# Transformer front end on one core: set-up stage and query stage written as one stage, token block by token block, and the output bias moved into the last-key product

## The chip, the cores and the metric

One core of a Trainium2 chip runs one program per launch. Five engines work side by side, each through its own list of instructions in order: PE (matmul, with its weight loads as a second row, PEld), DVE (vector), ACT (scalar and tables), POOL (GpSimd) and SP, which here only issues DMAs. They meet only through semaphores, and at the end of every stage (`nc.Block()`) all five wait for one another. The metric is the device time of one execution in microseconds (us).

## The reference

`x` is 128 batches of 32 tokens of 256 features, 4096 tokens in all; `ctx` has 257 keys per batch. Three layers follow each other: cross-attention with 16 heads, a state-space layer, and a mixture of 16 experts. Only the first is touched:

```python
x_n = layernorm(x)                                  # mean and variance over the 256 features
Q, K, V = x_n @ Wq + bq, ctx @ Wk + bk, ctx @ Wv + bv
attn = softmax(where(mask, Q @ K.T / 4, -inf))      # per head, 257 keys
x = x + (attn @ V) @ Wo + bo
```

## The kernel before

Tokens lie on partitions: `x_tok` holds 32 tiles of 128 tokens by 256 features, and a block is 4 tiles (512 tokens, `BLK`), so there are `NB` = 8 blocks. To keep fp32 precision a matmul is done as three (`split_matmul`): each operand is a high part, rounded to the type that TensorE reads fast, and a low part, the rest; lines 80 to 82 are these three products.

The stages are `set_up`, `queries`, `attention`, `recurrent`, `moe`, with a meeting of all engines between each two.

**set_up.** SP loads `x` in four pieces of 1 MB (L191). ACT issues the loads of the three weights, the mask, `Wo` and the biases (L198 to L203) and then copies each weight to its high part `wh` (L206); POOL builds the constant tiles and takes the low parts `wl` (L230). DVE takes the statistics of each tile (L263, L241), then the mask and a few constants.

**queries.** ACT takes the square root of all 32 tiles' variances (L115) and DVE the reciprocal (L110). Then for each block `n`: DVE normalises 4 tiles into `xn` (L136), PE transposes them into the PSUM banks `tp` (L147), ACT copies the high part (L155), DVE takes the low part (L162), PE multiplies by `Wq` in 12 products (L80 to L82), and ACT adds the bias and writes `q` (L341). There is one `xn`, so DVE normalises a block only when PE has transposed the one before.

Key 256, the last of each batch, is handled apart. Its values for all batches are one product into `vp` ("last values"), whose second half is `b_v @ Wo`. DVE spreads `vp` over heads into `v_blk` (four instructions, L393) and adds the second half to `b_o` (L398). Eight `values_out` steps (PE L322, ACT's copy L347) multiply `v_blk` by `Wo`; SP stores each in four DMAs (L371) to `vw` in HBM, where `attention` fetches it tile by tile. All eight stand behind the queries of block 0 in PE's and ACT's lists, with two buffers `vw_sb`. POOL adds `b_o` to all of `x_tok`, a block at a time (L414).

SP loads the first two pairs of context (`ctx_raw`, L365) ahead of the stores.

**attention.** 64 pairs of batches. For pair 0, ACT first copies the high part of its context (L624), POOL takes the low part (L666), and only then can PE start on the keys. Per two pairs PE closes with `p_blk`ᵀ times `vw`, the last key's product: 64 of its 128 rows are used, the others were set to zero once.

Of the kernel before, what the change touches and what calls it, by code (L numbers as in the profile page):

```python
# [119 lines left out]
class NormStage:  # L120

    def __init__(self, nc, m, c, xn, tp, xTh, xTl):
        self.nc, self.c, self.xn, self.tp, self.xTh, self.xTl = nc, c, xn, tp, xTh, xTl
        self.xn_ready, self.tp_ready = m.sem("xn_ready"), m.sem("tp_ready")
        self.hi_ready, self.lo_ready = m.sem("hi_ready"), m.sem("lo_ready")

    def normalise(self, dve, n):
        c = self.c
        wait(dve, self.tp_ready, n)
        for t in range(TPB):
            ti = n * TPB + t
            last = self.nc.vector.tensor_scalar(  # L136
                self.xn[:, t * DM:(t + 1) * DM], c["x_tok"][:, bass.ds(ti, 1), :].rearrange("p a d -> p (a d)"),
                c["mv"][:, bass.ds(ti, 1), 0], c["rstd"][:, bass.ds(ti, 1)], ALU.subtract, ALU.mult)
        last.then_inc(self.xn_ready, 1)

    def transposes(self, pe, n):
        pe.wait_ge(self.xn_ready, n + 1)
        wait(pe, self.hi_ready, n * CH)
        wait(pe, self.lo_ready, n * CH)
        for ci in range(CH):
            for t in range(TPB):
                last = self.nc.tensor.transpose(self.tp[ci][:, t * P:(t + 1) * P],  # L147
                                                self.xn[:, t * DM + ci * P:t * DM + (ci + 1) * P],
                                                self.c["ident"][:, :])
        last.then_inc(self.tp_ready, 1)  # L150

    def high(self, act, n):
        for ci in range(CH):
            act.wait_ge(self.tp_ready, n + 1)
            self.nc.scalar.activation(self.xTh[:, ci, bass.ds(n * BLK, BLK)], self.tp[ci][:, :], ACT.Copy  # L155
                                      ).then_inc(self.hi_ready, 1)

    def low(self, dve, n):
        for ci in range(CH):
            cols = bass.ds(n * BLK, BLK)  # L160
            dve.wait_ge(self.hi_ready, n * CH + ci + 1)
            self.nc.vector.tensor_tensor(self.xTl[:, ci, cols], self.tp[ci][:, :],  # L162
                                         self.xTh[:, ci, cols].bitcast(F32), ALU.subtract
                                         ).then_inc(self.lo_ready, 1)

    def ready(self, pe, n):
        pe.wait_ge(self.lo_ready, (n + 1) * CH)

def set_up(nc, a, c):

    with ExitStack() as ctx:
# [1610 lines left out]
```

## Time and profile before

| | us |
|---|---|
| median of 3 executions (1645.56 to 1646.75) | 1646.61 |
| the profiled execution | 1645.27 |
| its span, first to last instruction | 1643.6 |
| first instruction of ACT in `queries` | 26.25 |
| first transposes of PE | 29.63 |
| first product of PE in `attention` | 87.33 |

Over the whole span PE is busy 94% of the time, DVE 68%, ACT 50%, POOL 45%. The mean hides the beginning: the 40 slices of the page show PE at 2 tenths in the first slice of 41 us and 8 tenths in the second, then 9 or more.

A timeline row gives the start, the duration, the engine and line, the operation with the tile that it writes and those that it reads, how many instructions are merged into the row, and in brackets the idle time of the engine before it with what ended that idle time.

### The profile page before, as it was taken

The page shows a single profiled execution, that of the slowest core. Times are in us where ns is not written, and L with a number is a line of the kernel's source. Part 1 is how long each engine was busy: PE and PEld are TensorE (multiplying, and loading weights), DVE is VectorE, ACT ScalarE, POOL GpSimd, SP SyncE. Part 2 cuts the span into 40 slices and gives each one's busy share as a digit, 9 for nine tenths or more (in the row PEclk, how much of TensorE's full clock was granted, in tenths as well). Part 3 has the DMA queues.
Part 4 walks back from the last instruction along what each step waited for, and adds up shares of the span by engine and source line. Part 5 has one row for each costly group of instructions (what it writes and reads, how often), then busy time and mean ns, then how long its engine had stood idle before and what let it go on. Part 6 is the DMA issues. An engine that isn't in the chain of part 4 may idle for free. (4 is left out here: it accounts for less than half of the span.)

```text
span 1643.6 us, 47062 instructions
## 1 busy us (share of the span) xinstructions
PE 1546.1 (94%) x15440; PEld 1331.8 (81%) x15440; DVE 1118.3 (68%) x3951; ACT 823.6 (50%) x1995; POOL 738.7 (45%) x728
## 2 busy tenths in 40 slices
PE   2889999999999999999969988989999999999998
PEld 2678888888888888888758777877888888888887
DVE  6457777777777777777779887378655555565555
ACT  2466666666666666666556720742233333333332
POOL 1466666666666666666510326233233323333322
PEclk9999999999999999999989989999999999999999
DMA  5211111111111111111010000000000000000003
GB/s 163 51 55 43 54 52 44 53 43 53 54 42 53 46 50 54 42 53 51 8 46 1 1 1 20 11 20 1 20 10 10 19 10 10 10 10 19 0 0 102
DMA packets 38926, 56.91 MB, mean 35 GB/s; under 512 B 5664, under 2 KB 20000, under 8 KB 38880
## 3 DMA queue, kind: packets, MB, share of 16 engines
q1 hardware_dynamic: 37216, 55.01, 11.4%
q10 hardware_dynamic: 1664, 1.31, 0.3%
q8 instruction: 26, 0.43, 0.1%
q14 instruction: 20, 0.16, 0.0%
HBM read 50.02 MB, written 6.29 MB: 34 GB/s over the span
## 5 line engine op out<-in xcount | busy, mean ns | idle before, releaser
L1502 POOL TENSOR_TENSOR ex_h_lo<-ex_h,ex_h_hi 128x512 fp32r<-128x512 f32 x128 | 168.7, 1318 | 380.1 <-ACT ex_h_hi L1434 380.1
L632 ACT ACTIVATE at_prob<-at_prob,at_least 128x257 f32<-128x257 f32 x512 | 255.7, 501 | 151.1 <-DVE at_least L732 146.3
L672 POOL TENSOR_TENSOR at_prob<-at_prob,at_inv 128x514 f32<-128x514 f32 x256 | 261.8, 1044 | 66.4 <-DVE at_inv L740 66.4
L1568 DVE SCALAR_TENSOR_TENSOR g_x_tok<-ex_yp,e_weight,g_x_tok 128x256 f32 (+1 forms) x512 | 211.9, 477 | 104.3 <-PE ex_yp L82 104.3
L666 POOL TENSOR_TENSOR at_ctx_lo<-c_ctx_raw,at_ctx_hi 128x1028 fp32r<-128x1028 f32 x64 | 153.4, 2397 | 213.2 <-ACT at_ctx_hi L624 213.2
L732 DVE CUSTOM_DVE_ANT_0 at_prob<-at_sc,c_mask_add 128x257 f32<-128x257 f32 x512 | 194.5, 422 | 0.4 <-issue 0.4
L1434 ACT ACTIVATE ex_h_hi<-ex_h 128x512 fp32r<-128x512 f32 x128 | 80.8, 632 | 188.5 <-DVE ex_h L1561 188.5
L80 PE MATMUL at_pj<-at_ctx_hi,c_wh 128*128 128x258 f32 (+1 forms) x512 | 158.6, 310 | 5.2 <-POOL at_ctx_lo L666 4.9
L80 PE MATMUL at_pj<-c_wh,at_ctx_hi 128*128 128x256 f32 x512 | 162.5, 317 | 0.0
L80 PE MATMUL ex_yp<-ex_w_hi,ex_h_hi 128*128 128x256 f32 x544 | 154.3, 284 | 3.6 <-issue 2.7
L81 PE MATMUL ex_yp<-ex_w_hi,ex_h_lo 128*128 128x256 f32 x544 | 154.0, 283 | 0.0
L82 PE MATMUL ex_yp<-ex_w_lo,ex_h_hi 128*128 128x256 f32 x544 | 154.0, 283 | 0.0
L81 PE MATMUL at_pj<-at_ctx_hi,c_wl 128*128 128x258 f32 (+1 forms) x512 | 145.6, 284 | 0.0
L82 PE MATMUL at_pj<-at_ctx_lo,c_wh 128*128 128x258 f32 (+1 forms) x512 | 144.8, 283 | 0.0
L81 PE MATMUL at_pj<-c_wh,at_ctx_lo 128*128 128x256 f32 x512 | 144.2, 282 | 0.0
L82 PE MATMUL at_pj<-c_wl,at_ctx_hi 128*128 128x256 f32 x512 | 143.7, 281 | 0.0
L539 PE MATMUL at_sc<-g_ident,at_prob 128*128 128x128 f32 x1024 | 128.3, 275 | 2.9 <-POOL at_prob L672 2.9
L720 DVE COPY at_v_sb<-at_pj 128x512 f32<-128x512 f32 x128 | 88.2, 689 | 55.9 <-PE at_pj L82 55.9
L539 PEld LDWEIGHTS at_sc<-g_ident,at_prob 128*128 128x128 f32 x1024 | 114.3, 141 | 12.4 <-issue 5.6
L80 PEld LDWEIGHTS at_pj<-c_wh,at_ctx_hi 128*128 128x128 f32 x512 | 96.4, 188 | 30.9 <-issue 25.1
L638 ACT ACTIVATE at_pT<-at_sc 128x512 f32<-128x512 f32 x128 | 76.6, 598 | 77.1 <-PE at_sc L539 75.9
L80 PEld LDWEIGHTS ex_yp<-ex_w_hi,ex_h_hi 128*128 128x128 f32 x544 | 103.8, 191 | 9.4 <-issue 4.6
(243 smaller groups left out, 3990.5 us busy)
## 6 DMA issues: line engine op xcount, KB each, us to landing
c_ctx_raw<-in_ctxT SPq DMA_DIRECT2D x64, 514.0 KB, 3.9
e_w_raw<-in_w_exp SPq DMA_DIRECT2D x17, 384.0 KB, 3.0
g_x_tok<-in_x SPq DMA_DIRECT2D x4, 1024.0 KB, 12.9
out<-g_x_tok SPq DMA_DIRECT2D x8, 512.0 KB, 3.0
vw<-q_vw_sb SPq DMA_DIRECT2D x32, 64.0 KB, 1.7
at_vw<-vw SPq DMA_DIRECT2D x128, 16.0 KB, 1.6
rec_conv<-in_W_in SPq DMA_DIRECT2D x2, 512.0 KB, 4.3
r_w_out<-in_W_out SPq DMA_DIRECT2D x1, 512.0 KB, 4.3
```

Of the source, the lines that this page charges most:

```text
L80: nc.tensor.matmul(out, lhs[0], rhs[0], start=start, stop=False, **kw)
L81: nc.tensor.matmul(out, lhs[1], rhs[0], start=False, stop=False, **kw)
L82: return nc.tensor.matmul(out, lhs[0], rhs[1], start=False, stop=stop, **kw)
L539: last = nc.tensor.transpose(sc[2 * b + kt][:, i * P:(i + 1) * P], prob[:, b, i, kt * P:(kt + 1) * P], c["ident"][:, :])
L632: nc.scalar.activation(prob[:, b, g, :], prob[:, b, g, :], ACT.Exp, bias=least[b][:, g:g + 1], scale=-1.0, accum_out=total[b][:, g:g + 1]) ...
L666: nc.gpsimd.tensor_tensor(ctx_lo[par][:, :, :], ctx_raw[par][:, :, :], ctx_hi[par][:, :, :].bitcast(F32), ALU.subtract).then_inc(S["ctx_lo ...
L672: nc.gpsimd.tensor_tensor(prob[:, b, 2 * h:2 * h + 2, :], prob[:, b, 2 * h:2 * h + 2, :], inv[b][:, 2 * h:2 * h + 2].unsqueeze(2).to_broad ...
L720: nc.vector.tensor_copy(v_sb[par][:, b, :, :], pj[b][:, :].rearrange("p (k n) -> p k n", k=2)).then_inc(S[f"v{b}_ready"], 1)
L732: nc.vector.tensor_tensor_reduce(out=prob[:, b, g, :], in0=sc[g][:, 0:KEYS], in1=c["mask_add"][:, :], scale=-SCALE, scalar=-NEG, op0=ALU.a ...
L1434: nc.scalar.activation(h_hi[slot][:, :], h[ipar][:, :], ACT.Copy).then_inc(S["h_hi_ready"], 1)
L1502: nc.gpsimd.tensor_tensor(h_lo[slot][:, :], h[ipar][:, :], h_hi[slot][:, :].bitcast(F32), ALU.subtract).then_inc(S["h_lo_ready"], 1)
L1568: last = nc.vector.scalar_tensor_tensor(out=xt, in0=yp[ipar][:, t, :], scalar=c["weight"][:, bass.ds(ti, 1), bass.ds(e, 1)].rearrange("p a ...
```

## The change

`set_up`, `queries` and their helper class are replaced by one stage, `front`; `attention` gets its first context ready-made.

- `x` is loaded in 8 pieces, one per block, and statistics, square root, reciprocal and normalisation are done per block (`statistics`, `deviation`, `normalise`). There are two `xn` and two pairs of transposed tiles. PE's order is: transposes of block `n + 1`, queries of block `n`.
- ACT issues mask, last keys, Wv, Wq, `b_v`, `Wo` first, then loads the table for the square root with a dummy, then issues the rest. It now rounds the last keys (`last_hi`) and copies the last values out of PSUM (`v_flat`).
- POOL takes over from DVE the low part of the last keys, `b_wide` and the four `v_blk` products. It no longer adds `b_o` to `x_tok`.
- `values_out` is spread out behind the queries of blocks 2 to 6, the last one ahead of block 7's queries, with four buffers.
- The context of pair 0 is split in `front`, and a dummy loads the table for exp there. The mask arithmetic comes last on DVE.
- Row 64 of `p_blk` is set to one and row 64 of `vw` to the output bias, so that the last-key product adds the bias.

```diff
+        W_ORDER = (2, 0, 1)
+        VALUES_AFTER = ((), (), (0, 1), (2,), (3,), (4,), (5, 6), ())
...
+            transposes(0)
+            last_values()
+            for n in range(NB):
+                if n + 1 < NB:
+                    transposes(n + 1)
+                if n == NB - 1:
+                    values_out(NB - 1)
+                block_of_queries(n)
+                for i in VALUES_AFTER[n]:
+                    values_out(i)
...
+            act.wait_ge(S["last_in"], 16)
+            nc.scalar.activation(last_hi[:, :, :], last_raw[:, :, :], ACT.Copy).then_inc(S["last_hi_ready"], 1)
+            weight_high(W_ORDER[0])
+            deviation(0)
+            weight_high(W_ORDER[1])
+            high(0)
+            deviation(1)
+            act.wait_ge(S["v_ready"], 1)
+            nc.scalar.activation(v_flat[:, :, :].rearrange("p o b -> p (o b)"), vp[:, 0:DM], ACT.Copy
+                                 ).then_inc(S["v_flat_ready"], 1)
+            act.wait_ge(S["b_in"], 48)
+            for n in range(NB):
+                if n + 1 < NB:
+                    high(n + 1)
+                if n + 2 < NB:
+                    deviation(n + 2)
...
+            statistics(0)
+            normalise(0)
+            statistics(1)
+            for n in range(NB):
+                low(n)
+                if n + 1 < NB:
+                    normalise(n + 1)
+                if n == 0:
+                    dve.wait_ge(S["v_flat_ready"], 1)
+                    dve.wait_ge(S["b_in"], 48)
+                    nc.vector.tensor_tensor(c["b_o"][:, :], vp[:, DM:], c["b_o"][:, :], ALU.add).then_inc(S["b_o_ready"], 1)
+                if n + 2 < NB:
+                    statistics(n + 2)
...
+            pool.memset(p_blk[64:65, :], 1.0).then_inc(S["p_zero"], 1)
+            pool.wait_ge(S["p_zero"], 3)
+            pool.tensor_copy(vw[64:65, :], c["b_o"][64:65, :]).then_inc(S["p_zero"], 1)
```

In DVE's list, the end of `set_up` and the start of `queries` before (ahead of these rows stand the statistics of all 32 tiles):

```order
L249 RECIPROCAL set_keep<-set_keep 128x1
L250 TENSOR_SCALAR set_keep<-set_keep 128x1
L251 TENSOR_SCALAR c_mask_add<-c_mask_add,set_keep 128x257
L253 TENSOR_REDUCE c_query_of<-g_ident 128x32
L255 TENSOR_REDUCE c_batch_rows<-set_fours 64x2
L257 TENSOR_REDUCE c_odd_even<-c_head_rows 128x2
L241 BN_AGGR g_mv<-set_stats 128x2 x8
L173 UNCONDITIONAL_BRANCH
L376 UNCONDITIONAL_BRANCH
L108 TENSOR_SCALAR q_ve<-g_mv 128x32
L110 RECIPROCAL g_rstd<-q_sd 128x32
L136 TENSOR_SCALAR q_xn<-g_x_tok,g_mv,g_rstd 128x256 x4
```

and DVE's list now, from the first statistics on (tiles of the new stage begin with `f_`):

```order
L358 BN_STATS f_stats<-g_x_tok 128x6 x4
L361 BN_AGGR g_mv<-f_stats 128x2 x4
L367 RECIPROCAL g_rstd<-f_sd 128x4
L372 TENSOR_SCALAR f_xn<-g_x_tok,g_mv,g_rstd 128x256 x4
L358 BN_STATS f_stats<-g_x_tok 128x6 x4
L361 BN_AGGR g_mv<-f_stats 128x2 x4
L379 TENSOR_TENSOR f_xTl<-f_tp,f_xTh 128x512 x2
L367 RECIPROCAL g_rstd<-f_sd 128x4
L372 TENSOR_SCALAR f_xn<-g_x_tok,g_mv,g_rstd 128x256 x4
L399 TENSOR_TENSOR c_b_o<-f_vp,c_b_o 128x256
```

The first normalisation (`f_xn`) stands behind the statistics of 4 tiles; it stood behind those of 32 tiles, the mask and a meeting of the engines.

In POOL's list, from the weights' low parts to the end of `queries`, before:

```order
L230 TENSOR_TENSOR c_wl<-set_w_raw,c_wh 128x512 x3
L173 UNCONDITIONAL_BRANCH
L408 UNCONDITIONAL_BRANCH
L411 UNCONDITIONAL_BRANCH
L411 ISA
L414 ISA
L414 TENSOR_TENSOR g_x_tok<-g_x_tok,c_b_o 128x1024
```

and now:

```order
L329 TENSOR_TENSOR f_last_lo<-f_last_raw,f_last_hi 128x256
L325 TENSOR_TENSOR c_wl<-f_w_raw,c_wh 128x512 x2
L334 COPY f_b_wide<-c_b_v 128x256
L340 TENSOR_TENSOR f_v_blk<-f_v_flat,c_head_rows 128x64x8 x4
L325 TENSOR_TENSOR c_wl<-f_w_raw,c_wh 128x512
L347 TENSOR_TENSOR c_ctx_lo<-c_ctx_raw,c_ctx_hi 128x1028
```

The loop of eight additions over `x_tok` is gone, and the four `v_blk` products and the first context's low part have come in.

In ACT's list at the end of the stage, before (the last two rows are `attention`'s):

```order
L341 ACTIVATE c_q<-q_qp,c_b_qk 128x512 x2
L274 UNCONDITIONAL_BRANCH
L650 UNCONDITIONAL_BRANCH
L624 ACTIVATE at_ctx_hi<-c_ctx_raw 128x1028
L618 ACTIVATE at_k<-at_pj,c_b_qk 128x258
```

and now:

```order
L264 ACTIVATE c_q<-f_qp,c_b_qk 128x512 x2
L270 ACTIVATE f_vw_sb<-f_wp 128x512 x3
L294 ACTIVATE c_ctx_hi<-c_ctx_raw 128x1028
L296 ACT_TABLE_LOAD
L296 ACTIVATE f_warm<-f_eps 128x1
L264 ACTIVATE c_q<-f_qp,c_b_qk 128x512 x2
L122 UNCONDITIONAL_BRANCH
L644 UNCONDITIONAL_BRANCH
L612 ACTIVATE at_k<-at_pj,c_b_qk 128x258
```

The last three copies of `values_out`, the context's high part and a table load now stand ahead of the last block's bias.

## Rows read from the trace of the kernel before

**Rows 1.** Busy time in a stretch: length, engines' busy us, PEclk, DMA share, GB/s.

```profile
0.00:88.00 88.00, 47.78 (x243) 36.80 (x244) 44.10 (x131) 30.11 (x47) 28.10 (x30) 0.94 0.34 100
```

**Rows 2.** Loads and statistics: timeline, and one group of DMA issues (to landing).

```profile
1.35 0.60 ACTq L198 DMA_DIRECT2D set_w_raw<-in_Wk  x1
...
set_w_raw<-in_Wk ACTq DMA_DIRECT2D x1, 256.0 KB, 6.9
...
7.25 2.71 DVE L263 BATCH_NORM_STATS2 set_stats<-g_x_tok 128x6 f32<-128x256 f32 x8 [7.25 <-DMA g_x_tok<-in_x]
...
12.94 2.71 DVE L263 BATCH_NORM_STATS2 set_stats<-g_x_tok 128x6 f32<-128x256 f32 x8 [2.98 <-DMA g_x_tok<-in_x]
15.57 0.62 DVE L241 BATCH_NORM_AGGREGATE g_mv<-set_stats 128x2 f32<-128x6 f32 x8
```

**Rows 3.** First block of `queries`: timeline.

```profile
26.25 1.28 ACT L115 ACT_TABLE_LOAD   x1 [15.78 <-PEq L173]
...
27.80 0.35 DVE L110 RECIPROCAL g_rstd<-q_sd 128x32 f32<-128x32 f32 x1 [1.33 <-ACT q_sd L115]
28.19 1.38 DVE L136 TENSOR_SCALAR q_xn<-g_x_tok,g_mv,g_rstd 128x256 f32<-128x256 f32 x4
...
29.63 1.97 PE L147 MATMUL q_tp<-g_ident,q_xn 128*128 128x128 f32 x8 [29.63 <-DVE q_xn L136]
...
35.65 1.81 PE L147 MATMUL q_tp<-g_ident,q_xn 128*128 128x128 f32 x8
```

**Rows 4.** The last turn of the loop over blocks: timeline.

```profile
75.92 1.06 PE L147 MATMUL q_tp<-g_ident,q_xn 128*128 128x128 f32 x8 [0.27 <-DVE xt_xTl L162]
...
76.74 0.47 PE L80 MATMUL q_qp<-xt_xTh,c_wh 128*128 x1
...
77.13 1.09 ACT L155 ACTIVATE xt_xTh<-q_tp 128x512 f32 x2 [0.66 <-PE q_tp L147]
...
77.76 1.29 DVE L162 TENSOR_TENSOR xt_xTl<-q_tp,xt_xTh 128x512 fp32r<-128x512 f32 x2 [1.98 <-ACT xt_xTh L155]
...
78.49 0.69 ACT L341 ACTIVATE c_q<-q_qp,c_b_qk 128x512 f32 x1 [0.28 <-PE q_qp L82]
...
79.34 0.39 PE L82 MATMUL q_qp<-xt_xTl,c_wh 128*128 x1
```

**Rows 5.** DVE and POOL at the same time, and POOL alone: timeline.

```profile
38.63 5.47 DVE L136 TENSOR_SCALAR q_xn<-g_x_tok,g_mv,g_rstd 128x256 f32<-128x256 f32 x4
...
39.08 4.87 POOL L414 TENSOR_TENSOR g_x_tok<-g_x_tok,c_b_o 128x1024 f32 x2 [27.27 <-DVE c_b_o L398]
...
10.54 1.26 POOL L230 TENSOR_TENSOR c_wl<-set_w_raw,c_wh 128x512 fp32r<-128x512 f32 x1 [0.27 <-ACT c_wh L206]
```

**Rows 6.** `values_out` and its stores: timeline, and L371's issue to landing.

```profile
41.29 0.60 ACT L347 ACTIVATE q_vw_sb<-q_wp 128x512 f32<-128x512 f32 x1 [0.34 <-PE q_wp L322]
...
42.16 0.60 ACT L347 ACTIVATE q_vw_sb<-q_wp 128x512 f32<-128x512 f32 x1 [0.27 <-PE q_wp L322]
...
42.38 0.92 SPq L371 DMA_DIRECT2D vw<-q_vw_sb  x2
...
DMA to landing us min/median/max: 1.7/1.7/3.4
```

**Rows 7.** From `queries` to `attention`: timeline.

```profile
83.70 1.06 ACT L624 ACTIVATE at_ctx_hi<-c_ctx_raw 128x1028 fp32r<-128x1028 f32 x1 [0.50 <-PEq L274]
84.84 2.35 POOL L666 TENSOR_TENSOR at_ctx_lo<-c_ctx_raw,at_ctx_hi 128x1028 fp32r<-128x1028 f32 x1 [7.69 <-ACT at_ctx_hi L624]
...
87.33 0.55 PE L80 MATMUL at_pj<-at_ctx_hi,c_wh 128*128 128x258 f32 x1 [4.85 <-POOL at_ctx_lo L666]
```

**Rows 8.** PE's busy time and clock, columns as in rows 1.

```profile
44.00:46.00 2.00, 0.11 (x2) 0.14 (x4) 1.30 (x3) 0.60 (x1) 1.71 (x1) 1.00 0.57 137
46.00:48.00 2.00, 1.14 (x10) 0.62 (x11) 0.00 (x0) 0.60 (x1) 0.63 (x1) 0.87 0.57 136
48.00:50.00 2.00, 2.00 (x10) 0.94 (x11) 0.00 (x0) 0.60 (x1) 0.00 (x0) 0.50 0.44 104
```

More of the change, by code:

```diff
@@ L117, in inverse_deviation, with front @@
     return on_dve, on_act
[L120 to L171, printed above, removed]
+def front(nc, a, c):
     with ExitStack() as ctx:
-        m = Mem(nc, ctx, "set")
+        m = Mem(nc, ctx, "f")
         w_raw = m.sb("w_raw", [P, 3, CH, DM])
@@ new lines, in weight_high, with deviation, high @@
+            def weight_high(i):
+                act.wait_ge(w_in[i], 16)
+                nc.scalar.activation(c["wh"][:, i, :, :], w_raw[:, i, :, :], ACT.Copy).then_inc(S["w_high"], 1)
+            def deviation(n):
+                act.wait_ge(S["aggr"], (n + 1) * TPB)
+                nc.scalar.activation(sd[:, n * TPB:(n + 1) * TPB], c["mv"][:, n * TPB:(n + 1) * TPB, 1], ACT.Sqrt,
+                                     bias=eps[:, :]).then_inc(S["sd_ready"], 1)
+            def high(n):
+                act.wait_ge(S["tp_ready"], n + 1)
+                wait(act, S["q_ready"], (n - 1) * CH)
+                for ci in range(CH):
+                    nc.scalar.activation(xT[n % 2][0][:, ci, :], tp[ci][:, :], ACT.Copy).then_inc(S["hi_ready"], 1)
@@ new lines, in biased, with values_out @@
+            def biased(n):
+                for o in range(CH):
+                    act.wait_ge(S["q_ready"], n * CH + o + 1)
+                    nc.scalar.activation(c["q"][:, o, n * BLK:(n + 1) * BLK], qp[o][:, :], ACT.Identity,
+                                         bias=c["b_qk"][:, 0, o:o + 1]).then_inc(S["biased_q"], 1)
+            def values_out(i):
+                act.wait_ge(S["wp_ready"], i + 1)
+                wait(act, vw_out[i % 4], i // 4 * 64)
+                nc.scalar.activation(vw_sb[i % 4][:, :, :].rearrange("p t n -> p (t n)"), wp[i % 2][:, :], ACT.Copy
+                                     ).then_inc(S["vw_ready"], 1)
@@ L459, in arrived @@
         def arrived(eng, n, par):
[L460 removed]
+            wait(eng, S[f"ctx_in{par}"], ((n + par) // 2 if isinstance(n, int) else turn[0] + 2) * 16)
         def load(sp, n, par):
@@ L693, in _ @@
         def _(pool):
-            pool_ctx(pool, 0, 0)
+            for b in range(2):
+                pool_q(pool, 0, b)
             pool.memset(p_blk[:, :], 0.0).then_inc(S["p_zero"], 1)
```

369 lines of the change are left out of this document (175 added, 194 removed).

## Prediction

> **What bounds the kernel now.** Over the whole span PE is nearly always busy, so the places where it is not come first. The busy time of the first 88 us [rows 1] shows one: PE works 47.8 of them, DVE 44.1, ACT 30.1, POOL 28.1, and the DMAs are busy a third of the time. No engine is full; the stages stand one behind the other. The timeline then says where. PE's first instruction starts at 29.63, released by DVE's first normalisation [rows 3], because that stands behind the statistics of all tiles and a meeting of the engines, though the first megabyte of x was there at 7.25 [rows 2]. At the other end PE's first product of attention starts at 87.33 after 4.85 idle, released by POOL's low part of the first context [rows 7]. So what the change is worth is the shift of that 87.33, and I rebuild the new front end step by step up to that instruction.
>
> **Until the first transposes.** ACT's list puts the square root of block 0 behind the copy of Wv. Wv now has the mask and the last keys ahead of it on ACT's queue, 256 KB; the second weight before had as much ahead, was issued at 1.35 and landed 6.9 later, at 8.25 [rows 2]. So Wv is there at 8.3, and each us that it is later is one us of the end. The copy costs 0.6 (ACT's 128x512 copy, [rows 6]), so 8.9. The first half megabyte of x is there at 7.25 at the latest, its statistics take half of 2.71 and half of 0.62 [rows 2], 1.7 in all, so 8.9 too. Square root: from the table load's end, 27.53, to the reciprocal at 27.80 [rows 3] is 0.27, for eight times the columns; 0.2. The reciprocal took 0.35 for eight times the columns; 0.2 again. Normalising starts at 9.3 and takes 1.38 alone [rows 3].
>
> It is not alone. DVE's four normalising instructions were stretched to 5.47 beside two POOL instructions of 4.87 together [rows 5]: from the start of the first to the end of the second DVE got only what fits between them. POOL has the low parts of Wv and Wq to make here, 1.26 each [rows 5], from 8.9 to about 11.9; I let block 0's normalising end at 12.2, 1.5 late.
>
> **Until block 2.** Between the first and the second transposes PE has the last values, as before: 29.63 to 35.65 [rows 3], 6.0, at PE's slow clock both times. So the second transposes start at 18.2. ACT copies the last values out of PSUM to `v_flat` (new; half a 128x512 copy plus the hand-over, 0.5): 18.7. DVE has a new wait on that; queued behind it are the addition to `b_o` (0.4, half of a 128x512 copy [rows 6] and its start), the statistics of block 2 (1.7) and the low part of block 1. It gets there at 20.8; ACT's high part of block 1 (18.2 plus 1.8 for the transposes plus 0.6) is ready at about the same time, so the new wait costs next to nothing. Low part 1.29 [rows 4]: 22.1.
>
> From 18.7 POOL makes `v_blk`, then the low part of Wk. No row shows these products on POOL. The nearest has the same number of columns, 1.26 [rows 5]; the other end is 2.44, half of the 4.87. With 1.26 POOL is busy until 18.7 + 5 x 1.26 = 25.0, right across block 2's normalising, which ends at 25.4 where it would have ended at 23.7: 1.7 late. With 2.44 it is 4.7 more.
>
> A rule of the Trainium skill bears on this move (SBUF — State Buffer, "Who interferes with whom"): VectorE and GpSimd share one pair of ports, which one instruction holds to its end, and a VectorE `tensor_scalar` in its two-port mode needs it, while an instruction with at most one SBUF input outside that mode does not. It speaks against moving `v_blk` to POOL. By it the sum is as made here; without it the end comes 3.2 earlier. The trace agrees, with the 5.47 above.
>
> **Blocks 2 to 6.** From the end of normalising it is 0.06 to PE (28.19 + 1.38 to 29.63, [rows 3]), 1.21 from PE's start to ACT's, 0.63 to DVE's low part, 1.29 for that [rows 4]: 3.2. Block 2's low part ends at 28.6. The next block's normalising follows on DVE (0.2 + 1.38), so one turn of the chain is 4.8. DVE's work per turn is 1.29 + 0.2 + 1.38 + 1.7 = 4.6; PE's is 0.82 for the transposes, 2.84 for the queries (75.92 to 76.74, and 12/11 of 76.74 to 79.34, [rows 4]) and 0.87 for one `values_out` (41.29 to 42.16, [rows 6]), 4.5. So the chain sets the pace, with both engines close behind. Behind block 2 stand two `values_out`; PE's turn is then 5.4, 0.6 more. Low parts end at 33.4 (block 3), 38.8, 43.6, 48.4 (block 6). The pieces of x are no limit: the second megabyte was there at 12.94 [rows 2], and the statistics of block 7 are wanted after 40.
>
> PE's clock comes on top. PE is idle from the queries of block 0 (about 22.6) to the transposes of block 2 (25.5). After 2 us with 0.11 busy the granted clock was 0.87 and then 0.50 of full speed, the lower of the two levels [rows 8]. If block 1 runs wholly at 1.2 GHz, its transposes and queries take twice as long, 7.3, and the next transposes come 2.6 late; if it doesn't, 0. I take nearly the middle, 1.2.
>
> **The end.** From block 6's low part: 1.6 to the transposes of block 7 (50.0), 3.7 to the end of queries 6, 0.87 for value 5, 0.7 for its copy: 55.3. SP then has 12 stores to issue, 0.46 each (two took 0.92, [rows 6]), 60.8, and the last lands 1.7 later, 62.5. The meeting of the engines costs 0.5 [rows 7]. Beside that ACT: value 7's copy ends at 57.1, context 1.06 [rows 7], table load 1.28 [rows 3] and its dummy 0.2, two biases of 0.69 [rows 4], 61.0; POOL's low part of the context, 58.2 + 2.35 [rows 7] = 60.6. So the stores end last, the covered work by 1.5 us; there is no context left for PE to wait for. First product of attention: 62.5 + 0.5 + 1.2 = 64.2 against 87.33, **23.1 us** less.
>
> **Attention.** PE's products keep number and shape: the bias rides in a row of `p_blk` that was zero. POOL gains two one-row instructions and puts the queries of pair 0 ahead of the memsets; the next thing it owes is the context of pair 1, which ACT copies only after the keys. Nothing. The table load for exp leaves the stage, a gain of 0 to the 1.28 that such a load takes [rows 3]; I take 0, since the keys and values that PE works on then do not wait for exp. POOL's eight additions were off the path but for the stretched 5.47, which lies inside the 87.33.
>
> **Sum.** 1645.27, the profiled execution, less 23.1 is 1622.2. The median lies 1.3 above that execution: **1623.5 us**.
>
> **The rivals.**
> *POOL is not in the way.* If 128x512 products leave gaps in which DVE gets through, both delays (1.5 and 1.7) go: 1620.3. For it: the trace shows only products of twice the size [rows 5]. Against: those two followed one another without a gap, as `v_blk` will.
> *PE's clock stays low.* At 1.2 GHz PE's turn is 1.6 + 5.7 + 1.7 = 9.0 and not 4.8, so each further such block costs 4.2. One or two of them: 1628 to 1632. For it: [rows 8]. Against: in the loop PE had 0.27 idle ahead of the transposes and ran fast [rows 4], and a PE that is late is also a PE without gaps. Through all blocks it would eat the gain: eight times 4.2 is more than 23.1, less what the last values and the tail don't share, about 1645.
> *The loads come late,* so that the stage does not start as early as it says. 8 pieces and the weights share the DMAs; each us that Wv is late is one us. 3 to 5 us: 1626 to 1629. Against: the second weight's 8.25.
> *Slower:* `v_blk` on POOL, with its two repeated operands, costs far more than any row shows. POOL's four products hold DVE's normalising of block 2, one for one, and `values_out`. The change loses when four of them exceed their 5.0 by 23.1 + 3.3, at 7.9 us each; at 8.5 the time is 1652. Against: six times the nearest row.
>
> **How the numbers follow.** Forecast 0.62; POOL not in the way 0.14; clock low for one or two blocks 0.13, for all 0.03; loads late 0.05; slower 0.03. The range goes from 1617 (no POOL delay, no clock delay, Wv a little early) to 1633 (`v_blk` at 2.44 and a slow block, or two slow blocks) and leaves out the two rare cases and the worse half of the clock's. Faster by over 0.2% (3.3 us, about what a measurement of this kernel can tell from none): 0.62 + 0.14 + 0.13 + 0.05 = 0.94; within it 0.03; slower 0.03.
>
> **What would show it.** First transposes near 12; normalising of blocks 0 and 2 longer than 1.4 with POOL busy beside it; a turn of 4.8 from low part to low part; the last store landing after ACT's and POOL's last work; PE's first product of attention near 64, and everything from there on as long as before. It is wrong if attention itself changes its length, if PE's turn and not the chain sets the pace, or if the first normalising waits for something other than Wv.

## The result, and the profile after

| | before | after |
|---|---|---|
| median of 4 executions, us | 1646.57 (1645.56 to 1646.75) | 1620.66 (1619.85 to 1621.53) |
| the profiled execution | 1645.27 | 1620.87 |
| its span | 1643.6 | 1619.1 |
| first transposes of PE | 29.63 | 12.40 |
| first product of attention | 87.33 | 64.11 |
| first instruction of the recurrent stage | 826.8 | 801.8 |
| first instruction of the mixture of experts | 1022.5 | 997.5 |

The ratio of the medians is 0.9847, with a 95% interval of 0.9834 to 0.9859: 25.9 us less. 23.2 of them are there when PE starts attention. Between there and the recurrent stage the profiled execution lost another 1.8 (739.5 before, 737.7 after); the recurrent stage took 195.7 both times, the experts 0.5 longer.

The timeline of the changed kernel until block 2, some of its rows (columns as in [rows 2]), answers to [rows 3] and [rows 5]:

```profile
8.31 0.63 ACT L248 ACTIVATE c_wh<-f_w_raw 128x512 fp32r<-128x512 f32 x1 [2.19 <-DMA f_w_raw<-in_Wv]
...
9.02 1.26 POOL L325 TENSOR_TENSOR c_wl<-f_w_raw,c_wh 128x512 fp32r<-128x512 f32 x1 [2.02 <-ACT c_wh L248]
...
9.38 2.97 DVE L372 TENSOR_SCALAR f_xn<-g_x_tok,g_mv,g_rstd 128x256 f32<-128x256 f32 x4
...
10.61 1.27 POOL L325 TENSOR_TENSOR c_wl<-f_w_raw,c_wh 128x512 fp32r<-128x512 f32 x1 [0.32 <-ACT c_wh L248]
...
12.40 1.97 PE L179 MATMUL f_tp<-g_ident,f_xn 128*128 128x128 f32 x8 [12.40 <-DVE f_xn L372]
...
16.45 1.38 DVE L372 TENSOR_SCALAR f_xn<-g_x_tok,g_mv,g_rstd 128x256 f32<-128x256 f32 x4
...
18.43 1.38 PE L179 MATMUL f_tp<-g_ident,f_xn 128*128 128x128 f32 x8
...
19.14 4.31 POOL L340 TENSOR_TENSOR f_v_blk<-f_v_flat,c_head_rows 128x512 f32<-128x512 f32 x4 [5.59 <-ACT f_v_flat L281]
...
19.43 1.40 DVE L358 BATCH_NORM_STATS2 f_stats<-g_x_tok 128x6 f32<-128x256 f32 x4
...
21.03 1.25 DVE L379 TENSOR_TENSOR f_xTl<-f_tp,f_xTh 128x512 fp32r<-128x512 f32 x2
...
22.41 3.11 DVE L372 TENSOR_SCALAR f_xn<-g_x_tok,g_mv,g_rstd 128x256 f32<-128x256 f32 x4
23.40 1.32 POOL L325 TENSOR_TENSOR c_wl<-f_w_raw,c_wh 128x512 fp32r<-128x512 f32 x1
...
25.57 1.64 PE L179 MATMUL f_tp<-g_ident,f_xn 128*128 128x128 f32 x8 [2.95 <-DVE f_xn L372]
```

Wv ends ACT's wait at 8.31, and behind its copy follow the square root and the first normalising (9.38). That and block 2's (22.41) take 2.97 and 3.11, while the normalising in between (16.45) takes 1.38: at both, POOL is busy next to it. The statistics (19.43, 1.40) and the low part (21.03, 1.25) that ran beside `v_blk` were not stretched.

One turn of the loop, from the normalising of block 6 to its low part:

```profile
44.53 1.38 DVE L372 TENSOR_SCALAR f_xn<-g_x_tok,g_mv,g_rstd 128x256 f32<-128x256 f32 x4
...
45.16 1.08 PE L215 MATMUL f_wp<-c_w_o,f_v_blk 128*64 128x256 f32 x8
...
46.18 1.09 PE L179 MATMUL f_tp<-g_ident,f_xn 128*128 128x128 f32 x8
...
47.31 1.09 ACT L259 ACTIVATE f_xTh<-f_tp 128x512 fp32r<-128x512 f32 x2 [0.41 <-PE f_tp L179]
...
47.94 1.29 DVE L379 TENSOR_TENSOR f_xTl<-f_tp,f_xTh 128x512 fp32r<-128x512 f32 x2 [0.43 <-ACT f_xTh L259]
```

Low parts start at 27.88, 32.59, 38.27, 43.12, 47.94 and 52.76 (blocks 2 to 7): 4.71, 5.68 with two `values_out`, then 4.85, 4.82, 4.82. `xn` is ready at 45.91 and PE's transposes start only at 46.18, without an idle time noted: PE was still at the last values. The table of busy times by stretch says the same:

```profile
core 0: us, PE busy (x) PEld busy (x) DVE busy (x) ACT busy (x) POOL busy (x), PEclk, DMA share, GB/s
25.00:30.00 5.00, 4.43 (x17) 3.81 (x18) 4.19 (x16) 1.58 (x4) 0.00 (x0) 0.66 0.00 0
30.00:35.00 5.00, 5.00 (x29) 3.89 (x29) 4.64 (x18) 3.27 (x7) 0.00 (x0) 1.00 0.01 3
35.00:40.00 5.00, 5.00 (x35) 3.77 (x32) 3.67 (x14) 3.58 (x7) 0.00 (x0) 1.00 0.31 78
40.00:45.00 5.00, 5.00 (x30) 3.49 (x28) 4.50 (x17) 3.24 (x6) 0.00 (x0) 1.00 0.32 80
45.00:50.00 5.00, 5.00 (x32) 3.50 (x30) 4.53 (x16) 3.25 (x6) 0.00 (x0) 1.00 0.21 52
```

PE is full from 30 on; it was 47.8 of 88 busy before [rows 1]. The end of the stage, from the timelines of ACT, POOL, SP and PE, answers to [rows 7]:

```profile
36.39 25.74 SPq L166 DMA_DIRECT2D vw<-f_vw_sb  x32
...
58.29 1.06 ACT L294 ACTIVATE c_ctx_hi<-c_ctx_raw 128x1028 fp32r<-128x1028 f32 x1
59.37 1.28 ACT L296 ACT_TABLE_LOAD   x1
...
59.43 2.38 POOL L347 TENSOR_TENSOR c_ctx_lo<-c_ctx_raw,c_ctx_hi 128x1028 fp32r<-128x1028 f32 x1 [34.71 <-ACT c_ctx_hi L294]
...
60.77 1.25 ACT L264 ACTIVATE c_q<-f_qp,c_b_qk 128x512 f32<-128x512 f32 x2
...
64.11 0.55 PE L80 MATMUL at_pj<-c_ctx_hi,c_wh 128*128 128x258 f32 x1 [3.35 <-PEq L122]
...
69.83 0.69 PE L522 MATMUL at_sc<-at_k,at_q_now 32*64 32x257 f32 x16
```

ACT ends at 62.02 and POOL at 61.81; SP issues the last store at 62.13 and has its landing still to wait for. PE's queries end at 60.76, it then idles 3.35.

### The profile page after: what moved, and what is told of

The parts are those of the page before. It is cut to its first block and busy times, and to the rows that moved or that the text cites. A ratio compares the mean times of both kernels' runs of the same rounds, so it can differ in the third digit from the quotient of the medians.

```text
span 1619.1 us, 46836 instructions
## 1 busy us (share of the span) xinstructions
PE 1543.0 (95%) x15440; PEld 1329.0 (82%) x15440; DVE 1116.7 (69%) x3950; ACT 825.1 (51%) x2005; POOL 724.3 (45%) x729
## 5 line engine op out<-in xcount | busy, mean ns | idle before, releaser
L659 POOL TENSOR_TENSOR c_ctx_lo<-c_ctx_raw,c_ctx_hi 128x1028 fp32r<-128x1028 f32 x63 | 150.9, 2395 | 204.2 <-ACT c_ctx_hi L618 204.2
L80 PE MATMUL at_pj<-c_wh,c_ctx_hi 128*128 128x256 f32 x512 | 162.4, 317 | 0.0
L80 PE MATMUL at_pj<-c_ctx_hi,c_wh 128*128 128x258 f32 (+1 forms) x512 | 158.3, 309 | 3.4 <-PEq L122 3.4
L81 PE MATMUL at_pj<-c_ctx_hi,c_wl 128*128 128x258 f32 (+1 forms) x512 | 145.0, 283 | 0.0
L82 PE MATMUL at_pj<-c_ctx_lo,c_wh 128*128 128x258 f32 (+1 forms) x512 | 144.3, 282 | 0.0
L81 PE MATMUL at_pj<-c_wh,c_ctx_lo 128*128 128x256 f32 x512 | 144.0, 281 | 0.0
L82 PE MATMUL at_pj<-c_wl,c_ctx_hi 128*128 128x256 f32 x512 | 143.7, 281 | 0.0
L533 PEld LDWEIGHTS at_sc<-g_ident,at_prob 128*128 128x128 f32 x1024 | 114.1, 141 | 12.4 <-issue 5.9
L80 PEld LDWEIGHTS at_pj<-c_wh,c_ctx_hi 128*128 128x128 f32 x512 | 96.4, 188 | 30.9 <-issue 25.1
```

The source lines that it names most:

```text
L80: nc.tensor.matmul(out, lhs[0], rhs[0], start=start, stop=False, **kw)
L81: nc.tensor.matmul(out, lhs[1], rhs[0], start=False, stop=False, **kw)
L82: return nc.tensor.matmul(out, lhs[0], rhs[1], start=False, stop=stop, **kw)
L533: last = nc.tensor.transpose(sc[2 * b + kt][:, i * P:(i + 1) * P], prob[:, b, i, kt * P:(kt + 1) * P], c["ident"][:, :])
L659: nc.gpsimd.tensor_tensor(ctx_lo[par][:, :, :], ctx_raw[par][:, :, :], ctx_hi[par][:, :, :].bitcast(F32), ALU.subtract).then_inc(S["ctx_lo ...
```

## The experiments

Each is the changed kernel with the edit shown. Time of attention: from its first product to the first instruction of the recurrent stage, in the profiled execution. The two columns ahead of it are its beginning: from the first product to the first scores (`at_sc`), which in every kernel is the same 36 products on pair 0, and from there to the first product for the last key (`p_last`). Ratios are against the kernel before on the same chip.

| | first transposes | first product of attention | to the first scores | from there to `p_last` | attention | median, us | ratio (95%) |
|---|---|---|---|---|---|---|---|
| kernel before | 29.63 | 87.33 | 6.47 | 11.05 | 739.5 | 1646.57 | 1 |
| changed kernel | 12.40 | 64.11 | 5.72 | 10.86 | 737.7 | 1620.66 | 0.9847 (0.9834 to 0.9859) |
| the same once more | 12.44 | 64.10 | 5.97 | 10.87 | 738.6 | 1620.90 | 0.9852 (0.9836 to 0.9868) |
| 1 square root first | 8.98 | 61.31 | 5.97 | 10.87 | 738.9 | 1618.29 | 0.9834 (0.9814 to 0.9854) |
| 2 `v_blk` later | 12.65 | 63.00 | 6.95 | 10.84 | 738.1 | 1619.15 | 0.9842 (0.9826 to 0.9859) |
| 3 bias on POOL | 12.31 | 68.37 | 5.69 | 10.86 | 737.6 | 1627.80 | 0.9895 (0.9879 to 0.9912) |
| 4 context in attention | 12.34 | 66.85 | 6.86 | 10.86 | 738.0 | 1623.99 | 0.9871 (0.9854 to 0.9887) |
| 5 two products | 12.70 | 61.83 | 6.82 | 10.84 | 738.1 | 1620.19 | 0.9840 (0.9824 to 0.9857) |
| 6 no load for exp | 12.48 | 64.14 | 5.97 | 11.05 | 739.6 | 1621.20 | 0.9851 (0.9834 to 0.9869) |
| 7 values earlier | 12.56 | 62.47 | 4.45 | 10.85 | 737.9 | 1618.71 | 0.9841 (0.9825 to 0.9858) |
| 8 statistics first | 22.89 | 73.95 | 7.06 | 10.86 | 738.5 | 1632.40 | 0.9914 (0.9899 to 0.9930) |
| 9 values at once | 12.42 | 66.10 | 4.45 | 10.84 | 735.8 | 1620.47 | 0.9848 (0.9832 to 0.9865) |
| 10 four edits | 9.02 | 57.87 | 4.46 | 10.84 | 736.6 | 1614.99 | 0.9820 (0.9807 to 0.9833) |

Executions of one kernel differ by 1.7 to 6.5 us, so effects of 1 to 3 us are read from the first product of attention, and the medians only show the larger ones.

The first product is not yet the whole effect. Up to the first scores PE does the same work in every kernel, and what differs there is its clock. In runs 7, 9 and 10 PE idled 1.63 to 1.73 ahead of attention, the granted clock stayed at 1.00, and the stretch took 4.45 or 4.46. In all others PE idled 3.35 to 6.83, the clock in the first 2 us was 0.50 to 0.61, and the stretch took 5.69 to 7.06; with the same 3.35 to 3.37 of idle it lies anywhere in that range. It is read here as chance of the execution; the two runs of the changed kernel show 0.25 of it.

**1. The square root ahead of Wv's copy.** Is Wv what the start waits for, and is POOL what stretches the first normalising?

```diff
+            deviation(0)
             weight_high(W_ORDER[0])
-            deviation(0)
```

> ACT takes block 0's square root ahead of the copy of Wv instead of behind it. Theory (the stage starts when Wv has landed, and POOL's low part of Wv then lies in the way of block 0's normalising): the four normalising instructions of block 0 take 1.4 us and not 2.97, PE's first transposes start near 8.7 instead of 12.40, the last values wait for Wv's low part (about 10.3) and for b_wide (13.55), so the second transposes come near 15.4 instead of 18.43 and PE's first product of attention near 61.1 instead of 64.11: 3.0 us less, about 1617.7. Rival (something other than Wv holds the beginning, the last values or the biases): first transposes earlier, second transposes where they were, 0.

DVE's and PE's rows of this kernel:

```profile
7.54 1.38 DVE L372 TENSOR_SCALAR f_xn<-g_x_tok,g_mv,g_rstd 128x256 f32<-128x256 f32 x4
...
8.98 1.97 PE L179 MATMUL f_tp<-g_ident,f_xn 128*128 128x128 f32 x8 [8.98 <-DVE f_xn L372]
...
13.84 2.05 PE L194 MATMUL f_vp<-c_w_o,f_b_wide 128*128 128x256 f32 x4 [0.43 <-POOL f_b_wide L334]
```

The normalising starts 1.84 earlier and, done before POOL gets Wv, takes 1.38. Of the 3.4 at the first transposes 2.8 reach attention. The rest is lost in the last values: their product `b_v @ Wo` now waits for `b_wide` (ready at 13.69, 13.55 in the changed kernel), which POOL makes when the biases have landed.

**2. POOL waits with `v_blk` until block 2 is normalised**, and with Wk's low part until block 3 is.

```diff
             pool.wait_ge(S["v_flat_ready"], 1)
+            pool.wait_ge(S["xn_ready"], 3)
...
+            pool.wait_ge(S["xn_ready"], 4)
             weight_low(2)
```

> POOL makes v_blk only once block 2 is normalised, and Wk's low part only once block 3 is. Theory (a POOL instruction blocks DVE's normalising for its whole length): block 2's normalising takes 1.4 us and not 3.11, block 3's up to 0.5 longer than 1.38 since the last v_blk product reaches into it, first product of attention 1.2 to 1.7 earlier than 64.11, near 62.6, time about 1619.3. Rival (the 3.11 has another cause, such as operands that sit in memory together): 3.11 stays, 0.

Rows of DVE, PE and POOL:

```profile
22.73 1.39 DVE L374 TENSOR_SCALAR f_xn<-g_x_tok,g_mv,g_rstd 128x256 f32<-128x256 f32 x4
24.17 1.10 PE L179 MATMUL f_tp<-g_ident,f_xn 128*128 128x128 f32 x8 [0.60 <-DVE f_xn L374]
24.26 4.29 POOL L341 TENSOR_TENSOR f_v_blk<-f_v_flat,c_head_rows 128x512 f32<-128x512 f32 x4 [10.49 <-DVE f_xn L374]
27.34 2.32 DVE L374 TENSOR_SCALAR f_xn<-g_x_tok,g_mv,g_rstd 128x256 f32<-128x256 f32 x4
```

Block 2's normalising falls from 3.11 to 1.39, and now block 3's, beside the moved `v_blk`, is 2.32. So it is POOL's work and not something about block 2. Block 3 loses 0.94, where up to 0.5 was expected, and the net at attention is 1.1, a little under the range. At the first scores (69.95; 69.83 and 70.07 in the two runs of the changed kernel) nothing of it is left in this execution.

**3. The output bias back on POOL**, eight additions to `x_tok` behind Wk's low part; row 64 of `vw` stays zero.

```diff
             weight_low(2)
+            pool.wait_ge(S["b_o_ready"], 1)
+            for n in range(NB):
+                pool.wait_ge(S["xn_ready"], n + 1)
+                xb = c["x_tok"][:, n * TPB:(n + 1) * TPB, :]
+                nc.gpsimd.tensor_tensor(xb, xb, c["b_o"][:, :].unsqueeze(1).to_broadcast([P, TPB, DM]), ALU.add
+                                        ).then_inc(S["x_biased"], 1)
...
-            pool.memset(p_blk[64:65, :], 1.0).then_inc(S["p_zero"], 1)
...
-            pool.tensor_copy(vw[64:65, :], c["b_o"][64:65, :]).then_inc(S["p_zero"], 1)
```

> The output bias goes back to POOL's eight additions over x_tok (behind Wk's low part), and row 64 of the last-key product stays zero. Theory: the additions of blocks 0 to 2 stand on POOL without a gap from about 24.7 to 31.9, across block 3's normalising (29.29), which gets 1.6 to 2.5 longer; after that each addition fits between two normalisings. First product of attention 1.6 to 2.5 later, near 66.1, about 1622.7. Rival (the row in the last-key product costs PE something in attention, or nothing at all depends on it): attention gets shorter from first product to last, or 0 in all.

Rows of POOL and DVE:

```profile
19.04 4.29 POOL L340 TENSOR_TENSOR f_v_blk<-f_v_flat,c_head_rows 128x512 f32<-128x512 f32 x4 [5.57 <-ACT f_v_flat L281]
...
22.31 7.13 DVE L379 TENSOR_SCALAR f_xn<-g_x_tok,g_mv,g_rstd 128x256 f32<-128x256 f32 x4
23.30 1.31 POOL L325 TENSOR_TENSOR c_wl<-f_w_raw,c_wh 128x512 fp32r<-128x512 f32 x1
24.57 4.72 POOL L350 TENSOR_TENSOR g_x_tok<-g_x_tok,c_b_o 128x1024 f32<-128x1024 f32 x2
```

More than expected: 4.26 at attention. POOL works without a gap to 29.29, since the additions of blocks 0 and 1 may start at once, and the normalising, of 1.38, ends at 29.44. The median is 7 above the changed kernel's; the 2.7 beyond the 4.26 are not located, and the profiled span (1622.8) does not have them. Attention is as long without the bias row (737.6) as with it (737.7 and 738.6), so the row costs nothing that can be seen.

**4. The context of pair 0 split in attention**, as before.

```diff
-                    nc.scalar.activation(c["ctx_hi"][0][:, :, :], c["ctx_raw"][0][:, :, :], ACT.Copy
-                                         ).then_inc(c["ctx_hi_ready"], 1)
...
-            nc.gpsimd.tensor_tensor(c["ctx_lo"][0][:, :, :], c["ctx_raw"][0][:, :, :],
-                                    c["ctx_hi"][0][:, :, :].bitcast(F32), ALU.subtract).then_inc(c["ctx_lo_ready"], 1)
...
         def _(act):
+            act_ctx(act, 0, 0)
             act_k(act, 0, (1, 2, 3))
...
+            pool_ctx(pool, 0, 0)
```

> The first context is split into high and low part at the start of attention again, as in the kernel before. Theory (the stores end the front, ACT and POOL have slack there): the stage ends where it did, then 1.06 and 2.35 and two hand-overs stand ahead of PE, first product of attention near 67.6 instead of 64.11, 3.5 later, about 1624.2. Rival (ACT's tail ends the front): the stage ends 1.1 earlier, so 2.4 later in all.

PE's start of attention, and two stretches of the table of busy times:

```profile
66.85 0.55 PE L80 MATMUL at_pj<-c_ctx_hi,c_wh 128*128 128x258 f32 x1 [6.83 <-POOL c_ctx_lo L655]
...
25.00:27.00 2.00, 1.50 (x11) 1.41 (x12) 2.00 (x10) 0.37 (x1) 0.00 (x0) 1.00 0.00 0
27.00:29.00 2.00, 2.00 (x11) 1.59 (x9) 1.74 (x6) 1.59 (x4) 0.00 (x0) 1.00 0.00 0
```

The same two stretches of the changed kernel:

```profile
25.00:27.00 2.00, 1.43 (x9) 1.43 (x9) 2.00 (x10) 0.00 (x0) 0.00 (x0) 0.74 0.00 0
27.00:29.00 2.00, 2.00 (x6) 1.61 (x6) 1.23 (x4) 1.27 (x3) 0.00 (x0) 0.50 0.00 0
```

PE again waits for the context, as in [rows 7], and starts 2.74 later. This run also shows what PE's clock cost: ahead of block 2's transposes PE waited 1.99 here and the clock stayed at 1.00; in the changed kernel it waited 2.95 and the clock fell to 0.50, the lower level. From there to the next transposes it is 4.60 here and 5.32 there; in the changed kernel once more it is 5.27, behind a wait of 2.64. Without these 0.72 the context costs the expected 3.5.

**The changed kernel once more,** for the length of attention.

> The changed kernel itself, unaltered, once more. The prediction's step held that attention and everything behind it keep their length; in the first profile attention was 1.8 us shorter than before (from its first product to the first instruction of the recurrent stage 737.7 against 739.5). Theory: the shortening is real, made at its start (PE's clock back sooner, the table load for exp gone), so this run again shows 737.2 to 738.2 and a first product of attention at 63.9 to 64.4. Rival: it is chance from execution to execution, then this length lies anywhere from 737 to 740. Time 1620 to 1621.5 either way.

Attention took 738.6, outside the 737.2 to 738.2 of the theory. From the first product to `p_last` it was 16.58 and 16.84 in the two runs and 17.52 before. The table splits these 0.7 to 0.9: 0.5 to 0.75 lies ahead of the first scores and is PE's clock, which in four other runs came back later than before (6.82 to 7.06); 0.2 lies behind them. What lies behind `p_last` took 720.2 to 722.6 in the thirteen profiles, 722.0 before, so nothing more can be read from it.

**5. Two products instead of three in the queries.** Does the chain or PE set the pace?

```diff
-                        last = split_matmul(nc, qp[o][:, :], (c["wh"][:, 0, ci, o * P:(o + 1) * P],
...
+                        nc.tensor.matmul(qp[o][:, :], c["wh"][:, 0, ci, o * P:(o + 1) * P], xT[n % 2][0][:, ci, :],
+                                         start=ci == 0, stop=False)
+                        last = nc.tensor.matmul(qp[o][:, :], c["wh"][:, 0, ci, o * P:(o + 1) * P], xT[n % 2][1][:, ci, :],
+                                                start=False, stop=ci == CH - 1)
```

> The queries of each block leave out one of the three products (high part of x by low part of Wq: 4 of 12 matmuls, 0.93 us of PE's turn), so the queries are less exact; all else stays. The prediction said that the chain transposes, high part, low part, next normalising (4.8) sets the pace of blocks 3 to 6 and that PE's turn is 4.5. In the changed kernel PE has no idle there and its turn adds up to 4.82 (0.84 transposes, 2.96 queries, 1.02 values), while the chain without its wait for PE is 4.55. Theory PE sets the pace: the turn from low part to low part falls from 4.82 to 4.55 to 4.6, the one with two values from 5.68 to 4.8, and PE shows idle in each turn. Rival, the prediction's chain: the turn stays at 4.82. The end is a few us earlier by the theory (first product of attention at 60 to 62.5, since the last queries are shorter as well), and stays at 64 by the rival.

PE's transposes of two blocks in turn:

```profile
40.41 1.09 PE L179 MATMUL f_tp<-g_ident,f_xn 128*128 128x128 f32 x8 [0.63 <-DVE f_xn L373]
...
45.01 1.09 PE L179 MATMUL f_tp<-g_ident,f_xn 128*128 128x128 f32 x8 [0.65 <-DVE f_xn L373]
```

The turn falls to 4.60, the one with two values from 5.68 to 4.77, and PE now waits 0.63 to 0.65 in each turn but the one with two values. So in the changed kernel PE sets the pace, and the chain would allow 4.60. The first product of attention comes 2.3 earlier.

**6. No load of the table for exp in the front.**

```diff
-                    nc.scalar.activation(warm[:, :], eps[:, :], ACT.Exp)
```

> The dummy that loads the table for exp at the end of the front stage is left out, so attention loads it ahead of its first exp, as before the change. ACT's last work in the front ends 1.3 sooner, but the stores land last, so the first product of attention stays at 64.1 (plus or minus 0.3). If the load explains part of the shorter attention, the stretch from there to the recurrent stage grows from 737.7 by 0.4 to 1.3; the prediction took 0 for it, then it stays within 0.2. Time 1620.5 to 1622.

The load is back in attention, 1.28 ahead of the first exp at 71.53. From the first scores to `p_last` it took 11.05, as in the kernel before; the eleven profiles with the dummy took 10.84 to 10.87. So the load moved out of attention is worth 0.2 there. Attention took 739.6, the longest beside the 739.5 of before; the eleven others lie from 735.8 to 738.9. Whether more of the load's 1.28 counts further on, one execution does not settle with this spread.

**7. The last values one turn earlier.** Do the stores end the stage?

```diff
-        VALUES_AFTER = ((), (), (0, 1), (2,), (3,), (4,), (5, 6), ())
+        VALUES_AFTER = ((), (), (0, 1), (2, 3), (4, 5), (6,), (), ())
```

> The steps of the last values are moved one turn up: 2 and 3 behind block 3, 4 and 5 behind block 4, 6 behind block 5, 7 still ahead of block 7's queries. PE's work up to its last query is the same, so that this ends near 60.6 as now; SP's last stores are issued by about 59 and land by 61. Theory (the prediction's): the landing of the last stores, about 63.8, ends the stage, 1.8 behind ACT's biases (62.0) and POOL (61.8). Then the stage now ends with ACT and POOL, the first product of attention is at 62.2 to 62.6 and the time 1.5 to 1.9 less. Rival: ACT and POOL, or the meeting of the engines, cost as much by themselves, and the first product stays at 63.7 to 64.2.

SP's stores and PE's start of attention:

```profile
36.50 23.67 SPq L166 DMA_DIRECT2D vw<-f_vw_sb  x32
...
62.47 0.36 PE L80 MATMUL at_pj<-c_ctx_hi,c_wh 128*128 128x258 f32 x1 [1.72 <-PEq L122]
...
66.92 0.69 PE L522 MATMUL at_sc<-at_k,at_q_now 32*64 32x257 f32 x16
```

The last store is issued at 60.17 and not at 62.13, ACT ends at 62.02 as it did, and attention starts 1.64 earlier, 0.45 after ACT's end. The stores did end the stage, 1.64 behind ACT. The gain then grows: PE idled 1.72 and not 3.35, its granted clock stayed at 1.00, and the first scores come at 66.92 and not at 69.83, 2.9 earlier.

**8. All statistics first,** as in the kernel before.

```diff
-            statistics(0)
+            for n in range(NB):
+                statistics(n)
             normalise(0)
-            statistics(1)
...
-                if n + 2 < NB:
-                    statistics(n + 2)
```

> DVE takes the statistics of all eight blocks before it normalises block 0, as the kernel before did; all else as changed. Theory: what the change gains by its early start goes through one for one, because from block 2 on PE is full and gives nothing back: the statistics end near 21.9, the first transposes come at 23.5 (12.4 in the changed kernel), the first product of attention at 74.5 to 75.5, the time is 1631 to 1632.5; then some 11 of the 23.2 us at the hand-over to attention are the early start, and 12 the rest of the merging. Rival: with the statistics out of DVE's turn, and POOL's parts of the weights done before, the later stretch gets shorter and gives back several us; then the first product is at 68 to 73.

PE's first transposes and its start of attention:

```profile
22.89 1.97 PE L179 MATMUL f_tp<-g_ident,f_xn 128*128 128x128 f32 x8 [22.89 <-DVE f_xn L372]
...
73.95 0.55 PE L80 MATMUL at_pj<-c_ctx_hi,c_wh 128*128 128x258 f32 x1 [3.37 <-PEq L122]
```

The start moves by 10.49 and the hand-over by 9.84. Between them 0.7 is PE's clock, which stayed up at block 2 here; apart from that the early start goes through one for one. The 73.95 lies just under the theory's 74.5 to 75.5, whose first transposes stood at 23.5.

**9. The last values at one place,** behind block 0.

```diff
-        VALUES_AFTER = ((), (), (0, 1), (2,), (3,), (4,), (5, 6), ())
+        VALUES_AFTER = ((0, 1, 2, 3, 4, 5, 6), (), (), (), (), (), (), ())
```

> Steps 0 to 6 of the last values all stand behind the queries of block 0, as the kernel before had them (value 7 stays ahead of block 7's queries); all else as changed, with its four buffers. In the kernel before PE stood idle 4.7 us there for the copies, which waited for the stores. Theory: spreading them is worth about that, the first product of attention comes at 68 to 70 (64.1 in the changed kernel) and the time is 1624.5 to 1627. Rival: the loss is given back. ACT's fifth to seventh copies wait for stores and the low part of block 2 starts near 33 (27.9), but afterwards PE has no values in its turns, which fall from 4.82 to the chain's 4.6, and only value 7's stores are left at the end; then the first product comes at 63 to 65 and the time is 1619.5 to 1622.

ACT's last copy there, and the low part of block 2:

```profile
33.49 0.60 ACT L270 ACTIVATE f_vw_sb<-f_wp 128x512 f32<-128x512 f32 x1 [2.24 <-DMA vw<-f_vw_sb]
...
34.61 1.29 DVE L379 TENSOR_TENSOR f_xTl<-f_tp,f_xTh 128x512 fp32r<-128x512 f32 x2 [7.49 <-ACT f_xTh L259]
```

Neither range holds it. The copies wait for stores and block 2 is 6.7 late, but the turns without values run at 4.6 and nothing hangs over at the end: 4.7 come back and 2.0 remain at the start of attention. As in run 7 PE idled little there (1.73) and its clock stayed up, so the first scores come at 70.55, only 0.5 to 0.7 behind the two runs of the changed kernel. The median does not show these.

**10. Four edits at once:** 1, the two halves of `v_blk` and Wk's low part each behind another block's normalising, 7, and the context with the load for exp ahead of the biases of block 6.

```diff
             for o in range(CH):
+                pool.wait_ge(S["xn_ready"], 3 + o)
...
+            pool.wait_ge(S["xn_ready"], 5)
             weight_low(2)
...
                 if n == NB - 1:
                     values_out(NB - 1)
+                if n == NB - 2:
                     act.wait_ge(S["ctx_in0"], 16)
```

> Four edits at once: the square root of block 0 ahead of the copy of Wv; each half of v_blk and the low part of Wk wait until DVE has normalised blocks 2, 3 and 4, so that POOL works in between and not across; the last values one turn up, as in the run with the earlier values; ACT splits the context of pair 0 and loads the table for exp ahead of the biases of block 6 and no longer behind value 7. If the effects found one by one add up: normalising of blocks 0, 2 and 3 take 1.4 each, the transposes of block 2 start near 21.1 (25.57 in the changed kernel), and the first product of attention comes at 57.3 (56.5 to 58.3), the time is 1612.5 to 1615.5. If they hide one another (PE is full from block 2 on, so that POOL's places no longer matter), it is at 59 to 60.5 and the time at 1616 to 1618.

Rows of PE and POOL:

```profile
21.27 1.09 PE L179 MATMUL f_tp<-g_ident,f_xn 128*128 128x128 f32 x8 [0.15 <-DVE f_xn L375]
21.36 2.16 POOL L342 TENSOR_TENSOR f_v_blk<-f_v_flat,c_head_rows 128x512 f32<-128x512 f32 x2 [7.57 <-DVE f_xn L375]
...
57.87 0.36 PE L80 MATMUL at_pj<-c_ctx_hi,c_wh 128*128 128x258 f32 x1 [1.63 <-PEq L122]
```

The effects add up: normalising takes 1.38 in blocks 0, 2 and 3, PE waits 0.15 where it waited 2.95, and attention starts at 57.87, 6.24 earlier than in the changed kernel. PE idled 1.63 ahead of it, the clock stayed up, and the first scores come 7.5 earlier, at 62.33. The median, 1614.99 (1613.41 to 1618.54), is the lowest of all; its ratio's interval ends at 0.9833, where the changed kernel's begins at 0.9834.

## Why the prediction was right, step by step

The forecast was 1623.5 (1617 to 1633), the result 1620.66, by the mechanism that was forecast: the shift of attention's first product, to 64.11 where 64.2 stood. Two steps of that sum were off by 0.5 each and cancelled, which is luck: PE's clock was priced too high, and the way from block 6's low part to the last store too short. The 2.8 us that were missing came from behind it, 1.3 from what follows (attention 1.8 shorter, the experts 0.5 longer) and 1.5 from the step from the profiled execution to the median.

**Until the first transposes: right.** Wv at 8.31 (8.3), normalising from 9.38 to 12.35 (9.3 to 12.2). Run 1 shows both causes.

**Until block 2: right, with one price too high.** `v_flat` is there at 19.07 (18.7), block 2 normalised at 25.52 (25.4). A `v_blk` product took 1.08 and not 1.26. The normalising took 3.11 beside POOL and 1.39 without it (run 2), and 7.13 beside a longer train (run 3). The trace agrees with the rule of the Trainium skill (SBUF — State Buffer, "Who interferes with whom") that one instruction of VectorE or GpSimd holds the shared ports to its end. The rival that POOL is not in the way falls.

**Blocks 2 to 6: the pace was right, its cause wrong.** The prediction said that the chain sets it with 4.8, and PE has 4.5. Run 5 shows the chain at 4.60; PE sets the pace with 4.82, made of 0.84 for the transposes, 2.96 for the queries (2.84 had been taken) and 1.02 for a `values_out` (0.87 had been taken). The 0.87 was the interval between the first two copies of ACT in a row of such steps; PE itself took 1.02 for one alone and 2.89 for the three in a row behind block 6, so the interval was the price of one more and not of the first. The turn with two values cost 0.86 more than one with one, and not 0.6, because PE was already the limit. It is the case that the prediction named as one in which it would be wrong; that the number held is luck, since the two candidates (4.60 and 4.82) lay 0.22 apart.

**PE's clock: right in kind, 1.2 taken, 0.7 measured** (run 4), within its bounds of 0 to 2.6. It was down for part of block 2's transposes and about half of block 1's queries. The low part of block 6 ended at 49.23, between the 48.4 without and the 49.6 with this term; in run 4, where the clock stayed up, at 48.50.

**The end: right.** Last store issued at 62.13 (60.8 and 1.2 for the clock, 62.0), ACT at 62.02 (62.2 with that), POOL 61.81 (61.8); run 7 shows that the landing of the stores came last. From the end of block 6's low part to the last store's issue it was 12.90 and not 12.4, mostly because PE's turn is longer than taken here too; that is the 0.5 that cancelled. The prediction put 1.5 between the stores and ACT's end, and 1.64 came out when the stores were taken away.

**Attention: mis-sized.** 0 was taken; the profiled execution shows 1.8 less. Of this 0.75 is PE's clock ahead of the first scores, for which the prediction had no term. It is read as chance of this execution: the same stretch took 5.69 to 7.06 in the runs that waited as long ahead of attention, and 6.47 before. The table load made 0.2 (run 6). The remaining 0.9 is within what the rest of attention differs by from run to run (720.2 to 722.6). So as far as these runs show, the term should have been 0.2 and not 0; whether the load is worth its full 1.28 stays open.

**The median above the profiled execution: wrong.** The prediction added 1.3, because before the median lay that much above the profiled execution. After, it lies 0.2 below. Where one execution falls among the others is no property of the kernel that a changed one inherits; 1.3 belonged into the range and not into the sum.

**The rivals.** No load came late, `v_blk` cost 1.08 each and not the 7.9 at which the sign would have turned, and the clock did not stay low for whole blocks.

**Where the 23.2 come from,** by undoing one part each: the early start 9.8 (run 8), the bias off POOL 4.3 (run 3), the first context 2.7, or 3.5 without the clock (run 4), the spread values 2.0 (run 9). Undone one at a time, such parts need not add up; if they do, some 4 are left that no run shows apart: the meeting between the two stages, the second pair of transposed tiles and the two more `vw_sb` were not undone.

## What to carry to other kernels

When two engines' turns lie within a few per cent of each other, add up each from intervals between the same instructions in the same surroundings before naming the one that sets the pace; the number may hold with the wrong name, but the next edit then goes to the wrong engine. Work moved to POOL is free only in the gaps between the DVE instructions that it holds up, here the normalising: split it, and let each piece wait until DVE has passed (run 10). An early start is worth its full length where everything behind it is full, and a step that only waits in one place, like the last values, gives most of that back where it relieves a full engine elsewhere. Read a change ahead of a stage not only at PE's first product there but also behind the first stretch of equal work: a shorter wait kept the clock up and was worth another 1.3 (run 7).

## What was not expected of the hardware

- POOL's product of two repeated operands (128x512) took 1.08, less than the subtraction of two plain tiles of that size (1.26 to 1.32).
- Four DVE instructions of 1.38 in all ended 0.15 after a POOL train of 10.2, of which they had met the last 7.0: next to instructions that follow one another without a gap DVE got through next to nothing.
- A faster PE lost time: in the changed kernel the second transposes already ran partly at full clock (1.38; 1.91 in run 4), so PE reached the wait for block 2 sooner and waited 2.95 and not 1.99. There the clock fell to the lower level, and the turn took 0.72 longer than in run 4. That the longer wait is the cause is argued; other runs fit it, with 4.61 behind waits of 0.15 and 1.78 (runs 10 and 8) and 5.27 or 5.28 behind 2.46 to 2.66 (runs 1, 6, 7 and the changed kernel once more).
- Loading a table cost ACT 1.28 and no more: the next instruction started 0.01 behind it.
